# Loading the ranked weights of the limit search ahead of the second attention's weights

## The chip, the cores and the metric

The kernel runs on one core of one Trainium2 chip. The metric is device time in microseconds (us), the median of several executions.

## The reference

Two layers on x, each an attention over a context and a mixture of experts, every one added to x after a layer norm. The second layer's experts use weights that are changed by rank: the smallest 5% by magnitude are raised by 0.8 of themselves, the largest 5% lowered by as much, so the kernel must find the two limits in each of two 128x512 matrices.

```python
x = x + L0_xattn(layernorm(x), ctx, ctx, mask, Wq, Wo, W1, b1, W2, b2, ...)  # 16 heads of 8, then a feed-forward
x = x + L0_ffn(layernorm(x), gate_w, gate_b, expert_w, expert_b)             # top 2 of 8 experts
x = x + L1_xattn(layernorm(x), ctx, ctx, fside, Wq, Wk, Wv, Wo, 16)          # 16 heads of 64, INNER 1024
x = x + L1_ffn(layernorm(x), W1, b1, W2, b2, ln_gamma, ln_beta, Wr, br)      # 8 experts, 7 of them perturbed

def perturb(w):
    a = abs(w); s = sort(a.ravel()); k = int(w.size * 0.1 / 2)
    tier = where(a >= s[n - k], -1, where(a <= s[k - 1], 1, 0))
    return w + 0.8 * w * tier
```

x and ctx are 16 x 64 x 128, float32.

## The kernel before

All 1024 tokens live in SBUF as 8 tiles of 128 (two halves of 4). The work is cut into some 300 named steps, and a table, ORDER, gives the one order in which all engines walk through them: each engine goes down the list, does its part of a step, and waits on semaphores for what the others owe it. So an engine never overtakes inside its own queue: what stands behind a waiting instruction waits too.

Loads are not in that table. SyncE (SP) issues all of them at the start, in the order of the list LOADS, on one queue (L410), each counted on a semaphore named by its first field. The names that matter here:

- `ctx`, `w0`, `x`, `mask`: what the first steps need.
- `w1_qk`: Wo, Wq and Wk of the second attention, 512 KB each, in the tiles wo1, wq1, wk1 (the rows call the buffer raw). The semaphore counts all three, so a step that waits for `w1_qk` waits for the last.
- `ranked`: W1 and W2 of the second layer's experts, laid out for the limit search in ranked_w: each matrix twice, a copy on 32 partitions, 4 transfers of 256 KB.
- `row_b1`, `expert_b`, `ffn0_w`, `expert_w`, `w1_v`, `rows` and others follow.

The first steps in the order are transpose_w0, transpose_ctx, project_k0, fold_weights:qk,0, project_q0:0, fold_weights:qk,1, keys1:0, weight_T:wo1, scores0:0. fold_weights:qk (L1102) multiplies Wk by Wq head by head, so that the second attention's keys need one product only (keys1, L1193). It is the first step on TensorE that waits for `w1_qk`. ScalarE drains each product (L484). scores0 (L1135) belongs to the first attention and needs nothing of `w1_qk`; it stands behind the fold in TensorE's queue all the same.

The limit search is 31 rounds of three steps: decide (VectorE sets the next trial value, L751), sign (ScalarE compares 128x2048 values with it and sums, L575) and a count on TensorE (L1051). decide:0 is the only step that waits for `ranked`: VectorE takes the magnitude of ranked_w in place (L727). sign:0 waits for that, and stands on ScalarE behind the drains of the products before it in the order.

```python
elif step == "fold_weights":
    ps = begin(key)
    wait_loaded(pe, "w1_qk")
...
if r == 0:
    wait_loaded(dve, "ranked")
    magnitude(ranked_w[:], ranked_w[:]).then_inc(sem("keys_ready"), 1)
```

Of the kernel before, what the change touches and what calls it, by code (L numbers as in the profile page):

```python
# [15 lines left out]
P = 128  # L16
# [128 lines left out]
def build(nc, a, out):  # L145
# [29 lines left out]
    with ExitStack() as ctx:  # L175
# [36 lines left out]
        wq1, wk1, wv1, wo1 = (raw1[:, i] for i in range(4))  # L212
# [134 lines left out]
        for name in ("big_filled", "small_filled", "act_drained", "dve_drained"):  # L347
# [13 lines left out]
            ("w0", b_rows[2 * FC + 1:2 * FC + 2], a["L1_ffn_ln_gamma"].rearrange("(c p) -> c p", p=P)),  # L361
            ("w0", b_rows[2 * FC + 2:2 * FC + 3], a["L1_ffn_ln_beta"].rearrange("(c p) -> c p", p=P)),
            ("mask", mask_in[:], a["mask_Bx1xSxS2_bf0"].rearrange("(t b) o s k -> (b o s) t k", b=2)),
            ("w1_qk", wo1[:].rearrange("p h d -> p (h d)"), a["L1_xattn_Wo"]),
            ("w1_qk", wq1[:], a["L1_xattn_Wq"].rearrange("(h p) d -> p h d", p=P)),
            ("w1_qk", wk1[:], a["L1_xattn_Wk"].rearrange("(h p) d -> p h d", p=P)),
            ("ranked", ranked_w[0:32], a["L1_ffn_W1"].rearrange("(p r) f -> p (r f)", p=GROUP)),
            ("ranked", ranked_w[32:64], a["L1_ffn_W1"].rearrange("(p r) f -> p (r f)", p=GROUP)),
            ("ranked", ranked_w[64:96], a["L1_ffn_W2"].rearrange("(p r) f -> p (r f)", p=GROUP)),
            ("ranked", ranked_w[96:128], a["L1_ffn_W2"].rearrange("(p r) f -> p (r f)", p=GROUP)),  # L370
            ("row_b1", row_b1, a["L1_ffn_b1"].partition_broadcast(P)),
            ("expert_b", expert_b[:], a["L0_ffn_expert_b"]),
            ("ffn0_w", w1_0[:], a["L0_xattn_W1"].rearrange("(c p) d -> p c d", p=P)),
# [931 lines left out]
```

## Time and profile before

| | |
|---|---|
| median of 3 runs | 287.2 us (287.12, 291.52, 287.2) |
| the profiled execution | 286.99 us |
| its span, first to last instruction | 285.2 us |
| TensorE (PE) busy | 240.9 us, 84% of the span |
| VectorE (DVE), ScalarE (ACT) busy | 184.8 us and 185.1 us, 65% each |
| GpSimd (POOL) busy | 91.8 us, 32% |
| mean granted clock of TensorE | 0.936 |
| data moved by DMA | 7.70 MB, nearly all in the first 32 us |

Busy shares are averages over stages with different limits; the change concerns the first 22 us. A load's landing is its issue time plus the time to landing that the DMA view gives. A row of the timeline gives start, length, engine, line, what is written from what, and in brackets how long the engine was idle before it and what ended that.

### The profile page before, as it was taken

How to read it: one execution, taken by the hardware profiler on the slowest of the kernel's cores; microseconds unless marked ns; L12 is line 12 of the kernel's file. 1: busy time of each engine (PE TensorE's matmuls, PEld its weight loads, DVE VectorE, ACT ScalarE, POOL GpSimd, SP SyncE). 2: the span in 40 equal slices, each digit the busy share in tenths (PEclk: the TensorE clock that was granted, in tenths of full speed). 3: DMA queues.
4: the chain of work that ended last, by engine and by line, in shares of the span. 5: the costliest groups of instructions: out<-in, count | busy, mean ns of one | idle time of the engine just before them, and what ended most of it. 6: DMA issues, size and time to landing. Idle time of an engine off the chain costs nothing. (4 is left out here: it accounts for less than half of the span.)

```text
span 285.2 us, 4087 instructions
## 1 busy us (share of the span) xinstructions
PE 240.9 (84%) x1456; PEld 144.1 (51%) x1456; DVE 184.8 (65%) x498; ACT 185.1 (65%) x204; POOL 91.8 (32%) x66
## 2 busy tenths in 40 slices
PE   0899999889998999976739999579339999999893
PEld 0554597544757753463214437136322444859483
DVE  3746589678798338787984697955139386824333
ACT  1378677468977858458567899877743358970470
POOL 2257570243422021711152555333102034551100
PEclk9999989999997899999977999969956999999998
DMA  7998200000000000000000000000000000000101
GB/s 175 298 264 167 67 2 0 0 2 0 2 3 0 0 2 0 0 0 3 0 0 0 1 0 2 0 0 5 0 2 0 0 0 2 0 0 2 38 2 37
DMA packets 12906, 7.70 MB, mean 27 GB/s; under 512 B 3003, under 2 KB 12246, under 8 KB 12758
## 3 DMA queue, kind: packets, MB, share of 16 engines
q1 hardware_dynamic: 12886, 7.44, 10.4%
q8 instruction: 12, 0.20, 0.3%
q14 instruction: 8, 0.07, 0.1%
HBM read 6.91 MB, written 0.52 MB: 26 GB/s over the span
## 5 line engine op out<-in xcount | busy, mean ns | idle before, releaser
L575 ACT ACTIVATE below<-ranked_w,trial 128x2048 bf16<-128x2048 f32 (+1 forms) x31 | 61.9, 1997 | 13.6 <-DVE trial L751 13.4
L465 POOL TENSOR_TENSOR work<-work,row_max 128x1024 f32<-128x1024 f32 x16 | 30.6, 1909 | 22.8 <-DVE row_max L701 22.8
L1229 PE MATMUL big<-vo_w,ctx_T 128*64 128x512 f32 x128 | 34.7, 694 | 0.0
L447 POOL TENSOR_TENSOR rstd<-var_eps,half_exp 128x4 f32<-128x4 f32 x12 | 12.1, 1009 | 66.9 <-DVE var_eps L654 66.9
L1193 PE MATMUL big<-ctx_T,qk_w 128*128 128x512 f32 x64 | 33.0, 639 | 0.0
L484 ACT ACTIVATE wide<-big 128x1024 f32<-128x1024 f32 x16 | 16.1, 1022 | 18.6 <-PE big L1229 13.9
L477 POOL TENSOR_TENSOR work<-work,row_inv 128x1024 f32<-128x1024 f32 x8 | 15.3, 1908 | 34.7 <-DVE row_inv L973 34.7
L1051 PE MATMUL small<-signs,groups 128*128 128x1 f32 x62 | 10.8, 244 | 16.8 <-ACT below L575 16.8
L484 ACT ACTIVATE keys<-big 128x1024 f32<-128x1024 f32 x17 | 17.3, 1019 | 10.3 <-PE big L1193 8.2
L1051 PEld LDWEIGHTS small<-signs,groups 128*128 128x128 f32 x62 | 10.4, 206 | 26.7 <-issue 19.8
L472 POOL TENSOR_TENSOR work<-work,gates 128x1024 f32<-128x1024 f32 x8 | 15.5, 1943 | 23.2 <-ACT work L484 23.2
L458 POOL TENSOR_TENSOR wide<-keys,head_mask 128x1024 f32<-128x1024 f32 x8 | 15.1, 1896 | 21.6 <-PE big L1135 14.2
L701 DVE TENSOR_REDUCE row_max<-work 128x16 f32<-128x1024 f32 x16 | 19.5, 1220 | 0.5
L484 ACT ACTIVATE probs_T<-big 128x1024 f32<-128x1024 f32 x16 | 16.0, 1021 | 5.7 <-PE big L1044 5.6
L1229 PEld LDWEIGHTS big<-vo_w,ctx_T 128*64 128x64 f32 x128 | 9.9, 159 | 19.3 <-issue 18.1
L965 DVE TENSOR_REDUCE expert_sum<-work 128x128 f32<-128x1024 f32 x8 | 15.8, 1976 | 3.6 <-POOL work L472 3.5
L1213 PE MATMUL big<-expert_w_T,xn_T 128*128 128x512 f32 x32 | 18.0, 645 | 0.0
L1044 PEld LDWEIGHTS big<-ident,work 128*128 128x128 f32 x128 | 14.9, 148 | 5.5 <-issue 4.7
L494 ACT ACTIVATE work<-work 128x1024 f32<-128x1024 f32 x16 | 16.8, 1051 | 0.9 <-POOL work L465 0.9
L1044 PE MATMUL big<-ident,work 128*128 128x128 f32 x128 | 17.4, 285 | 0.0
L667 DVE TENSOR_SCALAR xn<-xt,moments,rstd 128x128 f32<-128x128 f32 x32 | 13.8, 493 | 4.7 <-POOL rstd L447 4.7
L1193 PEld LDWEIGHTS big<-ctx_T,qk_w 128*128 128x128 f32 x64 | 11.4, 199 | 10.2 <-issue 8.4
(193 smaller groups left out, 456.1 us busy)
## 6 DMA issues: line engine op xcount, KB each, us to landing
ranked_w<-in_L_ffn_W_dram SPq DMA_DIRECT2D x4, 256.0 KB, 6.9
ctx_tok<-in_ctx_dram SPq DMA_DIRECT2D x1, 512.0 KB, 4.2
xt<-in_x_dram SPq DMA_DIRECT2D x1, 512.0 KB, 5.0
raw<-in_L_xattn_Wo_dram SPq DMA_DIRECT2D x1, 512.0 KB, 4.2
raw<-in_L_xattn_Wq_dram SPq DMA_DIRECT2D x1, 512.0 KB, 5.1
raw<-in_L_xattn_Wk_dram SPq DMA_DIRECT2D x1, 512.0 KB, 6.5
w<-in_L_xattn_W_dram SPq DMA_DIRECT2D x2, 256.0 KB, 7.6
expert_w<-in_L_ffn_expert_w_dram SPq DMA_DIRECT2D x1, 512.0 KB, 8.6
```

The lines of the kernel that those rows point to most:

```text
L465: nc.gpsimd.tensor_tensor(buf, buf, by_head(row_max[:, t]), ALU.subtract).then_inc(sem(f"shifted{step[-1]}"), 1)
L472: nc.gpsimd.tensor_tensor(buf, buf, gates[:, t].unsqueeze(2).broadcast_to([P, E, D]), ALU.mult).then_inc(sem("experts_weighed"), 1)
L484: ins = nc.scalar.activation(dst, psum(key)[:] if src is None else src, func, **kw)
L494: nc.scalar.activation(buf, buf, ACT.Exp).then_inc(sem(f"exp{layer}"), 1)
L575: nc.scalar.activation(below[:], searched(r), ACT.Sign, bias=trial[:, r:r + 1], scale=-0.5 / bit_of(r), accum_out=signs[:, r:r + 1]).then_ ...
L701: V.tensor_reduce(row_max[:, t], buf, AX, ALU.max).then_inc(sem(f"max{layer}_ready"), 1)
L965: V.tensor_reduce(expert_sum[:], work_of("experts", t).rearrange("p h k -> p (h k)") .rearrange("p (e d) -> p d e", e=E), AX, ALU.add).the ...
L1044: ins = nc.tensor.transpose(dst[:, j * P:j * P + rows_in], src, ident[0:rows_in, 0:rows_in])
L1051: end(key, nc.tensor.matmul(ps[:, 0:1], groups[:], signs[:, r:r + 1], start=True, stop=True))
L1193: ins = nc.tensor.matmul(ps[:, g], qk_w[:, n[0]], ctx_T[:, g * TC:g * TC + TC], start=True, stop=True)
L1213: ins = nc.tensor.matmul(ps[:, j], xn_T[:, t * P:t * P + P], expert_w_T[:, 4 * j:4 * j + 4].rearrange("p e d -> p (e d)"), start=False, st ...
L1229: ins = nc.tensor.matmul(ps[KEYS * h2:KEYS * h2 + KEYS, j], ctx_T[:, at:at + KEYS], heads_j, start=True, stop=True)
```

## The change

The four `ranked` transfers move ahead of the three `w1_qk` transfers in LOADS. Nothing else is touched: the same bytes, the same shapes, the same waits.

```diff
             ("mask", mask_in[:], a["mask_Bx1xSxS2_bf0"].rearrange("(t b) o s k -> (b o s) t k", b=2)),
-            ("w1_qk", wo1[:].rearrange("p h d -> p (h d)"), a["L1_xattn_Wo"]),
-            ("w1_qk", wq1[:], a["L1_xattn_Wq"].rearrange("(h p) d -> p h d", p=P)),
-            ("w1_qk", wk1[:], a["L1_xattn_Wk"].rearrange("(h p) d -> p h d", p=P)),
             ("ranked", ranked_w[0:32], a["L1_ffn_W1"].rearrange("(p r) f -> p (r f)", p=GROUP)),
             ("ranked", ranked_w[32:64], a["L1_ffn_W1"].rearrange("(p r) f -> p (r f)", p=GROUP)),
             ("ranked", ranked_w[64:96], a["L1_ffn_W2"].rearrange("(p r) f -> p (r f)", p=GROUP)),
             ("ranked", ranked_w[96:128], a["L1_ffn_W2"].rearrange("(p r) f -> p (r f)", p=GROUP)),
+            ("w1_qk", wo1[:].rearrange("p h d -> p (h d)"), a["L1_xattn_Wo"]),
+            ("w1_qk", wq1[:], a["L1_xattn_Wq"].rearrange("(h p) d -> p h d", p=P)),
+            ("w1_qk", wk1[:], a["L1_xattn_Wk"].rearrange("(h p) d -> p h d", p=P)),
             ("row_b1", row_b1, a["L1_ffn_b1"].partition_broadcast(P)),
```

On SyncE, in the middle of the list of loads (raw is the buffer of Wo, Wq and Wk, keys that of row_b1), the difference is this:

```order
 L410 DMA mask_in<-in_mask_Bx1xSxS_bf_dram 128x8x64
+L410 DMA ranked_w<-in_L_ffn_W_dram 32x2048 x4
 L410 DMA raw<-in_L_xattn_Wo_dram 128x1024
 L410 DMA raw<-in_L_xattn_Wq_dram 128x8x128
 L410 DMA raw<-in_L_xattn_Wk_dram 128x8x128
-L410 DMA ranked_w<-in_L_ffn_W_dram 32x2048 x4
 L410 DMA keys<-in_L_ffn_b_dram 128x512
```

The four transfers of `ranked` go out before the three of `w1_qk`; what stands ahead of the seven and behind them keeps its place.

On ScalarE the queue is the same before and now. Here is the stretch from the drain of project_k0 to the first comparison of the search (below, signs):

```order
L484 ACTIVATE keys<-big 128x1024 [waits big_filled]
L484 ACTIVATE qk_w<-big 128x2x4x128 [waits big_filled]
L484 ACTIVATE keys<-small 128x512 [waits small_filled]
L484 ACTIVATE qk_w<-big 128x2x4x128 [waits big_filled]
L484 ACTIVATE keys<-big 128x1024 [waits big_filled]
L484 ACTIVATE ctx_tok<-big 128x1024 [waits big_filled]
L575 ACTIVATE below,signs<-ranked_w,trial 128x2048 [waits keys_ready]
```

Nothing moved there: the comparison stands behind the drains of fold_weights:qk,0, project_q0:0, fold_weights:qk,1, keys1:0 and weight_T:wo1, the five products that TensorE makes from the first fold on.

## Rows read from the trace of the kernel before

**Rows 1.** The page: busy tenths of TensorE and VectorE, and GB/s, in 40 slices.

```profile
PE   0899999889998999976739999579339999999893
DVE  3746589678798338787984697955139386824333
...
GB/s 175 298 264 167 67 2 0 0 2 0 2 3 0 0 2 0 0 0 3 0 0 0 1 0 2 0 0 5 0 2 0 0 0 2 0 0 2 38 2 37
```

**Rows 2.** Timeline, VectorE (DVE), 12 to 22 us.

```profile
13.59 1.12 DVE L667 TENSOR_SCALAR xn<-xt,moments,rstd 128x128 f32<-128x128 f32 x4 [1.13 <-POOL rstd L447]
18.39 2.42 DVE L727 TENSOR_SCALAR ranked_w<-ranked_w 128x2048 int32<-128x2048 int32 x1 [3.68 <-DMA ranked_w<-in_L_ffn_W_dram]
20.84 0.15 DVE L759 TENSOR_SCALAR doubled<-trial 128x1 f32<-128x1 f32 x1
21.95 1.23 DVE L697 SCALAR_TENSOR_TENSOR work<-big,mask_add 128x1024 f32<-128x1024 f32 x1 [0.95 <-PE big L1135]
```

**Rows 3.** Timeline, ScalarE (ACT), 20 to 24 us.

```profile
20.95 1.02 ACT L484 ACTIVATE ctx_tok<-big 128x1024 f32<-128x1024 f32 x1
21.85 2.00 ACT L575 ACTIVATE below<-ranked_w,trial 128x2048 bf16<-128x2048 uint16 x1
```

**Rows 4.** Timeline, TensorE (PE), 12 to 22 us.

```profile
12.36 2.48 PE L1072 MATMUL big<-ctx_T,wq_T 128*128 128x512 f32 x4 [0.25 <-ACT ctx_T L484]
14.77 1.16 PE L1102 MATMUL big<-raw 64*128 64x128 f32 x16
...
20.80 1.09 PE L1135 MATMUL big<-wide,keys 64*64 64x512 f32 x8
```

**Rows 5.** Timeline, SP's queue of DMA issues (L410), 5 to 12 us.

```profile
5.41 0.39 SPq L410 DMA_DIRECT2D mask_in<-in_mask_Bx1xSxS_bf_dram  x1
5.84 0.58 SPq L410 DMA_DIRECT2D raw<-in_L_xattn_Wo_dram  x1
6.47 0.43 SPq L410 DMA_DIRECT2D raw<-in_L_xattn_Wq_dram  x1
6.94 0.58 SPq L410 DMA_DIRECT2D raw<-in_L_xattn_Wk_dram  x1
7.56 3.87 SPq L410 DMA_DIRECT2D ranked_w<-in_L_ffn_W_dram  x4
```

**Rows 6.** DMA issues: count, KB each, us from issue to landing; ranked_w's is the last.

```profile
mask_in<-in_mask_Bx1xSxS_bf_dram SPq DMA_DIRECT2D x1, 64.0 KB, 3.4
raw<-in_L_xattn_Wk_dram SPq DMA_DIRECT2D x1, 512.0 KB, 6.5
ranked_w<-in_L_ffn_W_dram SPq DMA_DIRECT2D x1, 256.0 KB, 7.3
raw<-in_L_xattn_Wv_dram SPq DMA_DIRECT2D x1, 512.0 KB, 9.6
```

**Rows 7.** Last issue of ranked_w, and that of Wv, in the queue.

```profile
11.01 0.42 SPq L410 DMA_DIRECT2D ranked_w<-in_L_ffn_W_dram  x1
...
13.76 2.66 SPq L410 DMA_DIRECT2D raw<-in_L_xattn_Wv_dram  x1
```

**Rows 8.** Windows: engines' busy us, granted clock, DMA share, GB/s (last).

```profile
8.00:12.50 4.50, 3.97 (x17) 3.04 (x18) 3.77 (x19) 1.90 (x6) 1.03 (x1) 1.00 1.09 355
12.50:18.00 5.50, 5.50 (x38) 2.99 (x38) 1.12 (x4) 2.89 (x4) 3.04 (x3) 1.00 1.02 214
...
22.00:30.00 8.00, 8.00 (x52) 4.03 (x52) 5.41 (x6) 6.78 (x7) 7.12 (x4) 1.00 0.79 168
30.00:40.00 10.00, 10.00 (x98) 7.47 (x96) 7.59 (x14) 6.17 (x7) 6.69 (x5) 1.00 0.04 11
```

**Rows 9.** Waits of TensorE over the span: us in total, times, longest.

```profile
PE small L1051 <- ACT below L575: 16.8, 11, 2.5
PE small L1044 <- DMA b_rows<-in_L_ffn_ln_beta_dram: 8.3, 1, 8.3
PE small L1044 <- DVE xn L667: 7.7, 4, 3.5
```

**Rows 10.** Windows around pauses of TensorE: PE busy first, granted clock third last.

```profile
129.20:131.20 2.00, 0.00 (x0) 0.03 (x1) 1.11 (x9) 2.00 (x3) 0.80 (x1) 1.00 0.01 4
...
181.60:184.40 2.80, 0.35 (x2) 0.30 (x2) 2.68 (x4) 1.49 (x3) 1.00 (x2) 0.94 0.00 0
184.60:190.40 5.80, 3.35 (x12) 2.01 (x14) 4.12 (x9) 4.02 (x4) 3.27 (x2) 0.50 0.00 0
```

**Rows 11.** Timeline, TensorE: the same 16 matmuls of 512 columns twice.

```profile
188.31 4.92 PE L1229 MATMUL big<-vo_w,ctx_T 128*64 128x512 f32 x16
...
250.18 3.60 PE L1229 MATMUL big<-vo_w,ctx_T 128*64 128x512 f32 x16
```

## The prediction

> **What bounds the kernel now.** The page's slices come first [rows 1]: TensorE is the fullest engine and has work in nearly every slice from the second on, and the DMA rate is high in the first four slices only. So the loads can matter at the start and nowhere else, and the reader should go to the first 22 us. Next I read VectorE's timeline [rows 2]: the magnitude of ranked_w starts at 18.39 us after 3.68 us of waiting for its load. That is the wait that the order of loads makes. Is it on the path? What comes after it tells: the magnitude ends at 20.81, the small doubling at 20.99, and VectorE then waits another 0.95 us for TensorE's first scores. ScalarE reads the magnitudes first in sign:0 at 21.85, with no wait named, right behind the drain that began at 20.95 and took 1.02 [rows 3]. So the search starts when ScalarE is free, 1.04 us after its keys are ready. The 3.68 us are covered by TensorE's chain from the fold to scores0:0.
>
> That chain is the bound here [rows 4]. The fold starts at 14.77, as project_k0 runs out (12.36 + 2.48 = 14.84), and scores0:0 at 20.80. No row of its matmuls between the two names a wait. From 22 to 40 us TensorE is busy 18.00 of 18 us [rows 8]: whatever delays it here isn't made good there.
>
> **The change part by part.** What it removes: up to 3.68 us of VectorE's wait, worth nothing by the reading above. VectorE gets to the magnitude at 14.71 (13.59 + 1.12 [rows 2]), does it by about 17.1, and waits for scores0:0.
>
> What it moves: three transfers behind four others. Landings before are issue plus time to landing [rows 5 to 7]: the mask 5.41 + 3.4 = 8.8, Wk 6.94 + 6.5 = 13.4, the last of ranked_w 11.01 + 7.3 = 18.3. This last agrees with the 18.39 at which VectorE starts. The three of w1_qk (1.57 MB) thus take 4.6 us after the mask's landing, the four of ranked_w (1.05 MB) another 4.9 us. The reader should note that the smaller group is the slower one: the rate falls from 355 to 214 GB/s when its turn comes [rows 8]. In the new order, with the same bytes in the same shapes on one queue, the four land at about 8.8 + 4.9 = 13.7 and Wk at 13.7 + 4.6 = 18.3. TensorE's fold waits for Wk. With the 0.1 us that VectorE took from landing to start it begins at 18.4 instead of 14.77: **3.6 us later**.
>
> This is the term that decides, so both ends of it. The low end lets the slow rate vanish: all 2.62 MB at 355 GB/s from 8.0 us end at 15.4, and a landing follows the data by 0.9 (Wk's share of the data was through at about 12.5, where the rate changes, and Wk landed at 13.4): 16.3, or 1.6 us. The high end adds the 0.6 us by which such a sum may miss, half of what one ranked transfer takes (4.9/4): 4.2 us. I take 3.6, since the two groups' times are both measured, one behind the other, and the sum needs nothing but their exchange.
>
> SP's queue: Wo, Wq and Wk are now issued behind four issues that took 3.87 us together, 2.47 of it a hold in the first; without the hold they cost 4 x 0.42 = 1.7 us. So Wk's issue ends between 9.2 and 11.4 instead of 7.52. Its data have their turn only after 13, so nothing comes of it. The loads behind the seven see the same bytes ahead of them. The one that is needed soon is Wv, landing at 13.76 + 9.6 = 23.4 [rows 6, 7], wanted by a TensorE step that now also comes 3.6 us later.
>
> What queues behind the new wait: on TensorE project_q0:0, the second fold, keys1:0, Wo's transposes, scores0:0 and all the rest; on ScalarE the drains of these and sign:0; on VectorE the first scores. GpSimd has two key expansions that do not need the fold, and must then wait for scores0:0 to free its buffer. So no engine can run ahead by more than a step or two, and the shift passes on whole. Later waits of TensorE, 16.8 us for the search's comparisons and 7.7 us for norms [rows 9], are for steps that are shifted as well.
>
> The sum: 286.99 + 3.6 = 290.6 us against the profiled execution, 290.8 against the median of 287.2, which lies 0.2 above it.
>
> **The rivals.** *The clock falls too, and the kernel ends slower by over 2%.* TensorE now pauses from 14.84 to 18.4, 3.6 us. A pause of 2.0 us at 129 us kept the clock at 1.00; in a stretch with only two one-column matmuls from 181.6 on it fell to 0.50, that is 1.2 GHz, before 184.6, and was still there at 190.4 [rows 10]. What that costs: the same 16 matmuls took 4.92 us from 188.31 on and 3.60 at full clock [rows 11], 1.3 us more for the 2.1 us that they spent at half. The matmuls that follow the fold are as dense; I take 1.3 us, and 2.1 for a stretch at half that is over half as long again. Hence 290.8 + 1.3 to 2.1 = 292.1 to 292.9; 2% is 292.9, and it is passed if Wk lands 0.6 us late besides. Against it: pauses near 3.6 us with nothing in them don't occur behind the start, and 3.6 us lies between the two cases.
>
> The Trainium skill, TensorE: Matmul & The Clock Gate, section HAM oscillation, describes this very pattern: groups of matmuls that wait for a load in between start each time at half rate. By the rows that would be the 292.1 to 292.9 above; whether this single pause suffices no run here shows yet.
>
> *The transfers overlap.* If the queue works on w1_qk in the half that ranked_w leaves unused, Wk lands at 16.3 to 16.6 and the time is 287.2 + 1.6 = 288.8. For it: the DMA share stays at 1.02 while the rate is 214 [rows 8], so engines are held up rather than out of work. Against it: that same share says they have no time for other packets.
>
> *Not slower.* The search runs ahead and pays the shift back. Were sign:0 to start when its keys are ready, at 17.1 instead of 21.85, the 16.8 us that TensorE waits for comparisons in 11 places would shrink, and 3.6 us of them would make 287.2. It decides at one point: whether ScalarE can reach sign:0 before the folds' drains. Its queue has five drains ahead of it, all from products behind the fold, so it cannot, unless the order in which the engines work isn't the order in the table.
>
> **How the numbers follow.** Fold later by 3.0 to 4.2 us, clock as before: 55%, 290.2 to 291.4, likeliest **290.8**. The same with the clock lost: 27%, 292.1 to 292.9 and, with a late landing, up to 293.5; about 7 of the 27 lie above 292.9. Overlap: 12%, 288.8. Not slower: 6%, 287.2 or a little below. The range of 8 in 10 runs from 288.4 to 292.9: it leaves out the not-slower case and the late end of the clock's. A measurement of this kernel tells about 2% from no change, here 281.5 to 292.9. Faster by over 2% has no mechanism: 1%. Slower by over 2%: 8%. Within: 91%.
>
> **What the profile after would show.** VectorE's magnitude starts at about 14.7 with no wait for a DMA, or a short one. TensorE's first fold names a DMA wait on raw of about 3.5 us and starts at 18.4; scores0:0 starts at 24.4 and sign:0 at 25.5. The rate of 214 GB/s stands near 8 to 13 us, that of 355 behind it. The rest of the timeline is the old one, 3.6 us later. Wrong I would be if Wk landed before 16.5, if the granted clock fell in or right behind the pause, or if a wait further down came out shorter by the shift.

## The result and the profile after

The changed kernel takes 289.32 us against 287.02, the medians of 22 executions each. Some executions of either kernel are disturbed and several us longer, and without these the ratio is 1.0065 (95% interval 1.0041 to 1.009): 1.9 us longer, between 1.2 and 2.6. The forecast was 290.8, 3.6 longer. The direction was right and the size too large. The changed kernel's first profile is of an execution of 296.27 us, so the rows of after are those of a second profile of the same kernel (e1 below), whose execution took 288.31 us.

The page's slices, TensorE and GB/s:

```profile
PE   0779999979997999977739999759619999999893
...
GB/s 178 259 354 154 23 0 2 0 2 0 2 4 0 2 0 0 0 0 3 0 0 0 0 1 2 0 0 3 1 0 2 0 0 2 0 0 2 38 2 37
```

TensorE is less full in the second and third slice than in [rows 1], the high DMA rate stands a slice later, and the rest is the old picture. VectorE's timeline, 12 to 26 us, answers [rows 2]:

```profile
13.75 1.11 DVE L667 TENSOR_SCALAR xn<-xt,moments,rstd 128x128 f32<-128x128 f32 x4 [1.13 <-POOL rstd L447]
14.90 1.23 DVE L727 TENSOR_SCALAR ranked_w<-ranked_w 128x2048 int32<-128x2048 int32 x1
...
24.26 1.23 DVE L697 SCALAR_TENSOR_TENSOR work<-big,mask_add 128x1024 f32<-128x1024 f32 x1 [7.95 <-PE big L1135]
```

The wait for ranked_w is gone (3.68 us before), and the wait for the first scores has grown from 0.95 to 7.95 us. ScalarE's timeline answers [rows 3]:

```profile
23.25 1.02 ACT L484 ACTIVATE ctx_tok<-big 128x1024 f32<-128x1024 f32 x1
24.16 2.00 ACT L575 ACTIVATE below<-ranked_w,trial 128x2048 bf16<-128x2048 uint16 x1
```

The keys are ready at 16.1, yet sign:0 starts at 24.16 (21.85 before), still right behind the drain of weight_T:wo1. TensorE's timeline answers [rows 4]:

```profile
12.97 2.08 PE L1072 MATMUL big<-ctx_T,wq_T 128*128 128x512 f32 x4 [0.35 <-ACT ctx_T L484]
17.07 1.16 PE L1102 MATMUL big<-raw 64*128 64x128 f32 x16 [2.02 <-DMA raw<-in_L_xattn_Wk_dram]
...
23.10 1.09 PE L1135 MATMUL big<-wide,keys 64*64 64x512 f32 x8
```

The fold names a DMA wait on raw, starts at 17.07 instead of 14.77 and hands its 2.3 us on to scores0:0 (20.80 before). The queue's issues and the DMA view (its last figure is us from issue to landing) answer [rows 5 to 7]:

```profile
5.46 0.40 SPq L410 DMA_DIRECT2D mask_in<-in_mask_Bx1xSxS_bf_dram  x1
...
7.44 0.42 SPq L410 DMA_DIRECT2D ranked_w<-in_L_ffn_W_dram  x1
...
8.85 0.65 SPq L410 DMA_DIRECT2D raw<-in_L_xattn_Wk_dram  x1
```

```profile
mask_in<-in_mask_Bx1xSxS_bf_dram SPq DMA_DIRECT2D x1, 64.0 KB, 3.5
ranked_w<-in_L_ffn_W_dram SPq DMA_DIRECT2D x1, 256.0 KB, 5.6
raw<-in_L_xattn_Wk_dram SPq DMA_DIRECT2D x1, 512.0 KB, 8.2
```

Issue plus time to landing: the mask 9.0, the last of ranked_w 13.0, Wk 17.05. So ranked_w took 4.1 us behind the mask instead of the 4.9 of before, and w1_qk 4.0 behind ranked_w instead of 4.6 behind the mask. Wk was forecast for 18.3. The windows answer [rows 8]; the last column is GB/s, and the two rates have changed places:

```profile
8.00:12.50 4.50, 3.61 (x16) 2.99 (x16) 3.77 (x20) 1.28 (x5) 1.03 (x1) 1.00 1.00 218
12.50:18.00 5.50, 3.13 (x21) 1.73 (x20) 2.62 (x7) 1.84 (x3) 2.82 (x2) 1.00 1.10 358
```

The Trainium skill, SBUF — State Buffer, section Door 1, gives a transfer to 32 partitions half the ports; the trace agrees in direction in either order, 218 to 358 being 0.61.

TensorE's longest kind of wait in [rows 9], for the search's comparisons, is now this:

```profile
PE small L1051 <- ACT below L575: 16.0, 10, 2.5
```

It was 16.8 us in 11 places: 0.8 us given back at most, so the search doesn't run ahead.

One chance effect stands in the way when two single profiles are compared. Windows of 40 to 45 us, before and then after, granted clock third last:

```profile
40.00:45.00 5.00, 5.00 (x33) 5.00 (x33) 3.94 (x13) 3.87 (x7) 1.26 (x1) 0.66 0.02 3
```

```profile
40.00:45.00 5.00, 4.93 (x46) 4.88 (x46) 4.19 (x14) 4.58 (x6) 3.57 (x2) 1.00 0.01 3
```

In the profile of before the clock stood at half, 1.2 GHz, for 3.4 us of this window, in that of after it did not, and the two differ in the same way at other places further down. So the same steps are 2.3 us late before 40 us, 1.1 from 50 to 93 us and between 0.4 and 2.8 behind that, and the two profiled executions lie 1.3 us apart. It is no effect of the change: in a third profile of each kernel the clock fell near there in both (0.50 before from 40 to 45 us, 0.66 after from 42 to 47), and in a second one of before it did not.

One pair of profiles is free of it. The third profile of the changed kernel (e11 below) lost as much time to the clock as that of before, and in the same places. ScalarE's last comparison in before, then its first and its last in e11:

```profile
207.93 2.00 ACT L575 ACTIVATE below<-ranked_w,trial 128x2048 bf16<-128x2048 f32 x1 [0.79 <-DVE trial L751]
```

```profile
24.26 2.00 ACT L575 ACTIVATE below<-ranked_w,trial 128x2048 bf16<-128x2048 uint16 x1
...
210.40 2.00 ACT L575 ACTIVATE below<-ranked_w,trial 128x2048 bf16<-128x2048 f32 x1 [0.79 <-DVE trial L751]
```

The first comparison is 2.41 us late, the last 2.47, all 31 of them between 2.36 and 2.48, and the executions, 289.48 and 286.99 us, lie 2.49 apart. The fold is 2.41 late there (17.18). With the clock alike, its delay reaches the end whole.

### The profile page after: what moved, and what is told of

Its sections match the earlier page's. It is cut to its first block and busy times, and to the rows that moved or that the text cites. A ratio compares the mean times of both kernels' runs of the same rounds, so it can differ in the third digit from the quotient of the medians.

```text
span 294.5 us, 4087 instructions
## 1 busy us (share of the span) xinstructions
PE 248.6 (84%) x1456; PEld 149.2 (51%) x1456; DVE 183.6 (62%) x498; ACT 185.1 (63%) x204; POOL 92.2 (31%) x66
## 5 line engine op out<-in xcount | busy, mean ns | idle before, releaser
L575 ACT ACTIVATE below<-ranked_w,trial 128x2048 bf16<-128x2048 f32 (+1 forms) x31 | 61.9, 1997 | 13.9 <-DVE trial L751 13.7
L1229 PE MATMUL big<-vo_w,ctx_T 128*64 128x512 f32 x128 | 34.0, 683 | 0.0
L1193 PE MATMUL big<-ctx_T,qk_w 128*128 128x512 f32 x64 | 34.0, 657 | 0.0
L484 ACT ACTIVATE wide<-big 128x1024 f32<-128x1024 f32 x16 | 16.2, 1023 | 18.2 <-PE big L1229 13.5
L1051 PEld LDWEIGHTS small<-signs,groups 128*128 128x128 f32 x62 | 11.1, 219 | 25.1 <-issue 22.5
L484 ACT ACTIVATE probs_T<-big 128x1024 f32<-128x1024 f32 x16 | 16.1, 1024 | 6.6 <-PE big L1044 6.5
L1213 PE MATMUL big<-expert_w_T,xn_T 128*128 128x512 f32 x32 | 19.7, 700 | 0.0
L1229 PEld LDWEIGHTS big<-vo_w,ctx_T 128*64 128x64 f32 x128 | 9.9, 160 | 18.6 <-issue 17.4
L697 DVE SCALAR_TENSOR_TENSOR work<-big,mask_add 128x1024 f32<-128x1024 f32 x8 | 9.8, 1222 | 13.7 <-PE big L1135 13.3
L1149 PEld LDWEIGHTS small<-raw,probs_T 128*128 128x128 f32 x128 | 16.9, 211 | 2.3 <-issue 2.3
L494 ACT ACTIVATE work<-work 128x1024 f32<-128x1024 f32 x16 | 16.8, 1051 | 1.0 <-POOL work L465 0.9
```

The source lines that it names most:

```text
L484: ins = nc.scalar.activation(dst, psum(key)[:] if src is None else src, func, **kw)
L494: nc.scalar.activation(buf, buf, ACT.Exp).then_inc(sem(f"exp{layer}"), 1)
L575: nc.scalar.activation(below[:], searched(r), ACT.Sign, bias=trial[:, r:r + 1], scale=-0.5 / bit_of(r), accum_out=signs[:, r:r + 1]).then_ ...
L1051: end(key, nc.tensor.matmul(ps[:, 0:1], groups[:], signs[:, r:r + 1], start=True, stop=True))
L1149: ins = nc.tensor.matmul(ps[:, h * 2 * VW:(h + 1) * 2 * VW], probs_of(0, t)[:, h], values[:, :, h], start=True, stop=True)
L1193: ins = nc.tensor.matmul(ps[:, g], qk_w[:, n[0]], ctx_T[:, g * TC:g * TC + TC], start=True, stop=True)
```

## Experiments

Two theories stood at the start. **Passed on whole**: the fold waits for Wk, and the later fold is the later end. **Given back**: some of it is lost in covers further down or gained by the earlier search. Beside them, why was Wk sooner than the sum: **H1**, the group right behind the mask and the six tiny loads pays for them, whichever it is; **H2**, in the old order the slow packets of ranked_w held up Wk already.

**e1, the changed kernel again.**

> The changed kernel once more, for a profile in which the later clock is that of most runs. Theory A (the fold's delay is passed on whole; its size was mis-sized because Wk lands at 17.2 and not at 18.3): the first fold starts 2.2 to 2.6 us later than before, scores0:0 by as much if the clock holds in the pause, and the time is 289.2 to 289.6 against 287.0. Theory B (the delay is 2.5 us, but part of it is made good behind scores0:0): scores0:0 is 2.4 us late or more and the stages behind it are late by less, the time 288.0 to 288.8. Theory C (the pause itself costs clock): the granted clock falls to 0.50 within 4 us of the pause and scores0:0 is 4 us late, as in the first profile.

Measured: 290.58 us against 286.89, ratio 1.0095 (1.006 to 1.013), 2.7 us longer; its interval and that of the result overlap between 1.7 and 2.6 us. Its profile is the one above.

**e2, the wait without the loads.** The old order of loads; the fold also waits for ranked_w.

```diff
                     wait_loaded(pe, "w1_qk")
+                    if n == ("qk", 0):
+                        wait_loaded(pe, "ranked")
```

> The kernel before with its old order of loads; the first fold waits for the ranked weights too, so it starts at about 18.4 instead of 14.77, 3.6 us later, with no load moved. Theory A: the time is 3.6 us above before, 290.5 to 290.8 (ratio 1.0125), about 1.5 times the cost of the change. Theory B: under 2 us above before. Theory C: 3.6 us and a further 1 to 2 us in the runs in which the clock falls, 291.5 to 292.5.

Measured: 292.24 us, ratio 1.0166 (1.0124 to 1.0209), 4.8 us longer. TensorE's timeline, and two windows of the same profile:

```profile
18.46 2.08 PE L1104 MATMUL big<-raw 64*128 64x128 f32 x16 [3.56 <-DMA ranked_w<-in_L_ffn_W_dram]
20.47 2.07 PE L1079 MATMUL small<-xn_T,wq_T 128*128 128x512 f32 x2
...
27.08 1.09 PE L1137 MATMUL big<-wide,keys 64*64 64x512 f32 x8
```

```profile
17.00:22.00 5.00, 3.54 (x18) 2.31 (x18) 2.58 (x2) 1.02 (x1) 2.79 (x2) 0.52 1.10 307
22.00:26.00 4.00, 4.00 (x21) 2.52 (x21) 0.00 (x0) 1.62 (x2) 0.00 (x0) 0.74 0.78 124
```

The fold is 3.7 us late and scores0:0 6.3: the pause of 3.56 us took the clock down, and that alone cost 2.6 us, the first fold lasting 2.08 us instead of 1.16. This is the clock rival as written, at a higher price than its 1.3 to 2.1. One of the executions compared took 289.23, three 292.0 to 292.3: the rival is not certain at this length of pause. Both the delay and the clock's loss reach the end: beside e1, whose clock behind 40 us behaves alike, sign:0 is 3.98 us later, the last comparison 3.99, and the execution 3.96 (292.27 and 288.31).

**e3, the pause filled with empty work.** The changed kernel, and two throwaway matmuls of four passes in all ahead of the fold's wait; their result is overwritten.

```diff
                     ps = begin(key)
+                    if n == ("qk", 0):
+                        for _ in range(2):
+                            nc.tensor.matmul(ps[:, 0], wq0_T[:], ctx_T[:, 0:TC], start=True, stop=True)
                     wait_loaded(pe, "w1_qk")
```

> The changed kernel with two more matmuls of 128x512 (their product is overwritten) on TensorE between project_k0 and the first fold, so that 1.7 us of the pause is filled; the fold still waits for Wk and starts at the same time. Theories A and B: the time of the changed kernel within 0.3 us. Theory C: the clock no longer falls behind the pause; scores0:0 comes 1 to 2 us sooner than in the changed kernel's disturbed profile, and the median is 0.5 to 1.5 us below the changed kernel's.

Measured: 288.61 us, ratio 1.0066 (1.004 to 1.0092). The fold started at 17.15 after a wait of only 0.51 us, with the clock at 1.00 from 12.5 to 22 us. The ratio's interval overlaps that of the changed kernel, so by time alone the clock's share in the result can't be told from nothing. What it does show: with no pause to speak of, the late fold still costs 1.9 us.

**Does the changed kernel lose its clock in the pause?** Its first profile, that of the execution of 296.27 us, says yes, in a window and in TensorE's timeline:

```profile
18.00:21.00 3.00, 3.00 (x12) 1.27 (x12) 0.00 (x0) 1.15 (x2) 2.18 (x2) 0.50 1.13 356
```

```profile
17.25 1.58 PE L1102 MATMUL big<-raw 64*128 64x128 f32 x16 [1.95 <-DMA raw<-in_L_xattn_Wk_dram]
...
24.85 1.09 PE L1135 MATMUL big<-wide,keys 64*64 64x512 f32 x8
```

There the fold was 2.5 us late and scores0:0 4.05, so the clock took 1.6 us. The profile of e1, with a pause as long, and that of e11 (the changed kernel a third time, one execution) say no, at a granted clock of 1.00 from 12.5 to 22 us:

> The changed kernel a third time, for the landings and the clock in the pause. Wk lands at 16.9 to 17.3 and the fold starts 0.05 us behind it. If the clock falls in the pause, scores0:0 is 4 us later than in the kernel before and the time near 290.8; if not, 2.0 to 2.4 us and 287.7 to 288.9.

```profile
17.18 1.16 PE L1102 MATMUL big<-raw 64*128 64x128 f32 x16 [2.27 <-DMA raw<-in_L_xattn_Wk_dram]
```

e11's execution took 289.48 us, 0.6 above the range forecast for a clock that holds; it lost its clock near 45 us instead. So a pause of 2 us is followed by half clock in one of three profiles, and the one is that of the execution of 296.27 us. Of the executions of e1 that were compared, five lie at 287.7 to 288.9 and four at 290.6 to 291.1. Whether these four lost the clock in the pause was not seen: their mean granted clock, 0.937, is also that of e11, which kept it there.

**e4, e13, e14, half of the move.** Two of the four ranked transfers ahead of w1_qk, two behind.

```diff
+            ("ranked", ranked_w[0:32], a["L1_ffn_W1"].rearrange("(p r) f -> p (r f)", p=GROUP)),
+            ("ranked", ranked_w[32:64], a["L1_ffn_W1"].rearrange("(p r) f -> p (r f)", p=GROUP)),
             ("w1_qk", wo1[:].rearrange("p h d -> p (h d)"), a["L1_xattn_Wo"]),
...
             ("w1_qk", wk1[:], a["L1_xattn_Wk"].rearrange("(h p) d -> p h d", p=P)),
-            ("ranked", ranked_w[0:32], a["L1_ffn_W1"].rearrange("(p r) f -> p (r f)", p=GROUP)),
-            ("ranked", ranked_w[32:64], a["L1_ffn_W1"].rearrange("(p r) f -> p (r f)", p=GROUP)),
             ("ranked", ranked_w[64:96], a["L1_ffn_W2"].rearrange("(p r) f -> p (r f)", p=GROUP)),
```

> Two of the four ranked transfers go ahead of the second attention's weights, two behind. By the landings after the change (four ranked transfers 5.0 us, then the three others 4.0 us) Wk lands at 8.1 + 2.5 + 4.0 = 14.7, where project_k0 ends. Theory A: the fold starts at 14.8 to 15.2 and the time is 287.0 to 287.4. By the landings before the change (4.9 and 4.6 us) Wk would land at 15.9 and the time would be 288.1. Theory C: no pause over 1.2 us, the clock holds.

Measured: 286.89 us, ratio 0.999 (0.9967 to 1.0013): no change. In its one profile, of an execution of 292.47 us, Wk landed at 16.26 and the fold started at 16.26, 1.5 us late, which speaks against passing on whole. Hence two more profiles of the same kernel:

> The kernel with two ranked transfers moved, for a second profile. If its first profile was typical, Wk lands at 16.0 to 16.4 and the fold starts 1.2 to 1.6 us later than in the kernel before, which has to show behind 45 us as well unless the clock makes it good. If that landing was an exception, Wk lands at 14.7 to 15.3 and the fold starts by then; this is what its unchanged time speaks for.

> The same kernel once more, for the spread of Wk's landing between executions: within 0.3 us of the look before it in both readings.

The first fold in e13, then in e14:

```profile
18.20 1.16 PE L1102 MATMUL big<-raw 64*128 64x128 f32 x16 [3.40 <-DMA raw<-in_L_xattn_Wk_dram]
```

```profile
14.95 1.16 PE L1102 MATMUL big<-raw 64*128 64x128 f32 x16 [0.28 <-DMA raw<-in_L_xattn_Wk_dram]
```

With loads split like this Wk's landing isn't one number: 14.9, 16.3 and 18.2 in three executions, where the whole move gave 16.9 to 17.2 five times and the old order 13.4 to 14.4 six times. The time went with it: 290.13 us for the fold at 18.20, 286.73 for that at 14.95. But the 3.4 us are not the 3.25 of the folds alone. In e13 the clock also fell behind the pause (0.68 from 20 to 25 us, 1.00 in e14), so sign:0 comes 4.8 us behind e14's; 1.2 of that went where e14's clock fell from 40 to 45 us (0.66, and 1.00 in e13). So the pair agrees with passing on and does not test it by itself. The executions of e4 that were compared took 284.5 to 287.6, the range of e14 and not of e13; that the fold was early in them is inferred, and why the landing scatters is open.

**e6, what the cover of the search is worth.** The old order, with ranked_w behind Wv.

```diff
-            ("ranked", ranked_w[0:32], a["L1_ffn_W1"].rearrange("(p r) f -> p (r f)", p=GROUP)),
...
             ("w1_v", wv1[:], a["L1_xattn_Wv"].rearrange("(h p) d -> p h d", p=P)),
+            ("ranked", ranked_w[0:32], a["L1_ffn_W1"].rearrange("(p r) f -> p (r f)", p=GROUP)),
...
```

> The kernel before with the ranked weights moved the other way, behind the four loads that follow them up to Wv (1.77 MB). They land at about 23.5, the magnitude runs from 23.6 to 26.0 and now stands on the path of the first scores on VectorE. Theory A: the wait for the ranked weights was covered by 1.0 us in the kernel before, so 26.0 in place of 20.8 costs 5.2 - 1.0 = 4.2 us: 291.0 to 291.4 (ratio 1.0145). If the search's start had no cover, 5.2 us. Wk, now followed by other loads than the ranked ones, lands by the same queue at 13.4 if a landing depends on what stands ahead only, and sooner, at 12.9 to 13.1, if the large packets behind it held it up.

Measured: 290.25 us, ratio 1.0107 (1.0047 to 1.0167), 3.1 us longer where 4.2 was expected. VectorE's timeline:

```profile
24.61 1.23 DVE L727 TENSOR_SCALAR ranked_w<-ranked_w 128x2048 int32<-128x2048 int32 x1 [9.50 <-DMA ranked_w<-in_L_ffn_W_dram]
```

sign:0 came at 25.86, 4.0 us late, with 4.17 us of ScalarE's idle time before it; the steps behind it were 2.7 to 2.8 late. The keys were ready 5.0 us late (25.84). So the load of ranked_w has about 1 us of cover at sign:0, a further 1.2 us are made good before the second comparison, and the rest is a cost: there was nothing to gain by loading it sooner, and there is something to lose by loading it much later. The fold stood at 14.50. With no ranked_w packet behind them the three of w1_qk landed no sooner (13.4), which speaks against H2.

**e7, the pause filled with work.** The changed kernel; transpose:attn0,1 and project_q0:1, which otherwise come later, ahead of the fold.

```diff
-    norm:attn0,1 project_k0 fold_weights:qk,0 decide:0 ...
+    norm:attn0,1 project_k0 transpose:attn0,1 project_q0:1 fold_weights:qk,0 decide:0 ...
```

> The changed kernel's loads, with the transposes and the query product of the first attention's second half (2.2 us of TensorE's work that stood near 42 us) put between project_k0 and the first fold. Theory A: the pause of 2.0 to 2.4 us is used, the stages behind 45 us come when they came before, and the time is 286.8 to 287.3, against 288.9 to 289.7 for the changed kernel. Theory C (the pause costs by the clock alone): 288 to 288.5, as with the two empty matmuls.

Measured: 288.2 us, ratio 1.0055 (1.002 to 1.009). The forecast of 286.8 to 287.3 was missed. The fold comes at 17.69, behind project_q0:1, which itself waits 1.21 us for ScalarE's drain; scores0:0 is 2.9 us late against before. What came back is best read beside e1, whose clock behaves alike up to 85 us: sign:0 comes 0.6 us later than in e1, and from 59 us on the comparisons come 0.3 sooner. So 0.9 us came back where the two steps used to stand, and some 2 us of the fold's delay stayed, which agrees with the measured 1.6 (0.6 to 2.6). The ratio's interval overlaps those of the changed kernel.

**e8, the fold's other bound.** The old order of loads; the context's transposes and project_k0 earlier on TensorE.

```diff
-    norm_stats:attn0,0 transpose_w0 transpose_ctx expand_mask norm:attn0,0 norm_stats:attn0,1 transpose:attn0,0
-    norm:attn0,1 project_k0 fold_weights:qk,0 ...
+    norm_stats:attn0,0 transpose_ctx transpose_w0 expand_mask norm:attn0,0 norm_stats:attn0,1 project_k0
+    transpose:attn0,0 norm:attn0,1 fold_weights:qk,0 ...
```

> The kernel before with its loads, and the context's transposes ahead of the small weights' and project_k0 ahead of the transposes of x on TensorE and ScalarE. The context lands at 5.0, so TensorE no longer waits for the small weights until 8.3 with everything behind it. Theory A with the sign turned: the fold is bound by Wk, which lands at 13.5, starts 1.2 us sooner than 14.8, and the whole of that is gained: 285.6 to 286.0 (ratio 0.996). Theory B: half of it or nothing.

Measured: 285.89 us, ratio 0.9978 (0.9951 to 1.0006), no difference that can be told. The forecast time was met, but not for its reason, and that is luck: the fold starts 0.4 us sooner and not 1.2. TensorE's timeline:

```profile
9.79 3.78 PE L1072 MATMUL big<-ctx_T,wq_T 128*128 128x512 f32 x4 [0.68 <-ACT b_cols L484]
13.36 1.06 PE L1044 MATMUL small<-ident,xn 128*128 128x128 f32 x4
14.35 1.72 PE L1102 MATMUL big<-raw 64*128 64x128 f32 x16
```

Wk lands at 13.96, and the fold names no wait: it starts when the transposes of x end, behind a project_k0 that began earlier but took 3.78 us. The fold itself took 1.72 us instead of 1.16, and sign:0 comes 0.14 us later than before.

**e9 and e10, the tiny loads moved away.** e9 is e8 with the six loads of gate_w and b_rows behind expert_w, and a step of their own for their transposes. e10 is e9 with ranked_w ahead of w1_qk: the change of this study, without tiny loads ahead of the seven.

```diff
             ("w0", wo0[:], a["L0_xattn_Wo"]),
-            ("w0", gate_w[:], a["L0_ffn_gate_w"]),
...
             ("expert_w", expert_w[:], a["L0_ffn_expert_w"].rearrange("e o d -> o e d")),
+            ("small_rows", gate_w[:], a["L0_ffn_gate_w"]),
...
```

> On top of the context-first kernel (old order of w1_qk and ranked), the six loads of gate weights and bias rows, a few KB in all, go behind the expert weights, and their transposes are a step of their own near 41 us. Theory H1 (the queue's poor rate between 7 and 8.5 us, 180 to 205 GB/s, comes with these small loads and is what the first group behind them pays for): w1_qk now follows full loads, takes 4.0 to 4.3 us, Wk lands at 11.0 to 12.0, the last ranked load at 16.0 to 16.5. Theory H2 (w1_qk takes 4.7 to 5.0 us because the ranked packets stand right behind it): Wk lands at 12.3 to 13.0. Theory A: the fold starts at Wk's landing or at the end of project_k0, whichever is later, 12.0 to 12.6, and 2.2 to 2.8 us are gained whole: 284.0 to 284.8 (ratio 0.991).

> The same with the change on top: ranked ahead of w1_qk. H1: without the small loads ahead the order no longer changes when the last of the seven lands; Wk lands when the last ranked load landed in the pair's other kernel, within 0.3 us, at 16.0 to 16.5. H2: it lands 0.9 to 1.4 us sooner than that. Theory A: the time is above the pair's other kernel by the difference of their folds, 3.5 to 4.3 us by H1, 3.0 or less by H2.

e9 took 285.84 us, ratio 0.9953 (0.9922 to 0.9983), 0.5 to 2.2 us less than the kernel before and the only version here that the interval tells from it as faster. The forecast of 284.0 to 284.8 was missed, and since e9 also has e8's order, what the tiny loads alone are worth in time isn't separated. e10 took 289.42 and 290.61, 3.6 and 4.8 us more than e9, where H1 wanted 3.5 to 4.3. The windows from 7 to 8.5 us of four kernels tell H1: before, e1, e6, e9.

```profile
7.00:8.50 1.50, 0.22 (x1) 0.25 (x2) 1.39 (x9) 0.00 (x0) 0.00 (x0) 1.00 1.06 189
```

```profile
7.00:8.50 1.50, 0.00 (x0) 0.00 (x0) 1.25 (x8) 0.00 (x0) 0.00 (x0) 1.00 1.27 280
```

```profile
7.00:8.50 1.50, 0.08 (x1) 0.11 (x2) 1.30 (x9) 0.00 (x0) 0.00 (x0) 1.00 1.06 204
```

```profile
7.00:8.50 1.50, 0.69 (x2) 0.29 (x2) 1.22 (x8) 1.23 (x3) 0.00 (x0) 1.00 0.97 343
```

Where w1_qk stands right behind the tiny loads the queue moves 189 to 204 GB/s in that stretch (180 to 241 in six profiles); without tiny loads 343, in a stretch that lies later in w1_qk's turn, since e9 issues it 2 us sooner. Where ranked_w stands behind them, whose own rate is 218, it moves 280 (243 to 286 in five profiles): nothing is lost. Then the last of the seven, its issue and its DMA view, in e9 and then in e10:

```profile
9.66 0.42 SPq L411 DMA_DIRECT2D ranked_w<-in_L_ffn_W_dram  x1
```

```profile
ranked_w<-in_L_ffn_W_dram SPq DMA_DIRECT2D x1, 256.0 KB, 7.4
```

```profile
7.83 1.20 SPq L411 DMA_DIRECT2D raw<-in_L_xattn_Wk_dram  x1
```

```profile
raw<-in_L_xattn_Wk_dram SPq DMA_DIRECT2D x1, 512.0 KB, 9.3
```

That is 17.06 and 17.13. Without the tiny loads the order of the two groups doesn't move the end of the seven, in one execution each; with them it moved it from 18.3 to 17.05, and from 18.3 to 18.9 in three profiles of before to 16.9 to 17.2 in the five with the whole move. In that H1 holds, and H2, which wanted Wk in e10 0.9 to 1.4 us sooner than e9's last ranked load, falls. Wk's own landing in e9 doesn't fit H1: it was expected at 11 to 12 and came at 12.46, 4.9 us behind the mask's (7.6), which is what H2 had said for e9. TensorE's timeline in e9, then in e10:

```profile
8.74 3.78 PE L1078 MATMUL big<-ctx_T,wq_T 128*128 128x512 f32 x4 [0.54 <-ACT wo_T L485]
...
13.09 1.16 PE L1108 MATMUL big<-raw 64*128 64x128 f32 x16
```

```profile
17.18 2.08 PE L1108 MATMUL big<-raw 64*128 64x128 f32 x16 [4.11 <-DMA raw<-in_L_xattn_Wk_dram]
```

In e9 the fold is 1.7 us earlier than before, waits for no load and is bound by project_k0 and the transposes. In e10 it is 4.1 us later than in e9 and runs at half clock (0.50 from 18 to 21 us).

**e5 and e12, the kernel before again**, one execution each (291.42 and 293.09 us), for the scatter of the landings and not for their times.

> The kernel before once more, for a second profile. Theory A (what the change costs is the fold's delay, passed on whole): the fold starts at 14.7 to 14.9 again, Wk lands at 13.3 to 13.6. Theory B (part of the delay is made good near 41 us, where the first profile of before shows half clock and the changed kernel's shows none): if the fall of the clock at 40.7 us belongs to the kernel before, it is there again, at 39.5 to 42; if it is chance, it is not.

> The kernel before a third time. Its last ranked load lands at 18.2 to 18.9, 1.2 to 1.8 us behind the changed kernel's Wk; the fold starts at 14.5 to 15.2, when project_k0 ends, with no wait for a load. The fall of the clock near 41 us is there or not, by chance: with it the time is 286.9 to 287.5, without it 286.0 to 286.9.

Their folds start at 15.14 and 14.53, with Wk at 14.4 and 13.9 and the last of ranked_w at 18.9 and 18.6. The mean start of before is 14.81 (14.77, 15.14, 14.53), of the changed kernel 17.17 (17.25, 17.07, 17.18).

## Why the prediction was right in direction and wrong in size

**Not the bound: the wait for ranked_w.** Right. Its 3.68 us vanished and nothing got shorter by it; sign:0 stayed behind ScalarE's drains.

**The chain from the fold.** Right. The fold is the first to wait for w1_qk, and its delay is scores0:0's and sign:0's delay, 2.3 us each in e1's profile.

**The size of the delay.** Here the prediction failed, in this sentence: "I take 3.6, since the two groups' times are both measured, one behind the other, and the sum needs nothing but their exchange." The fold came 2.35 us later in the mean of three profiles each, between the 1.6 of the low end and the 3.6. The groups' times were not their own. The exchanged seven ended sooner: at 18.3, 18.9 and 18.6 in the three profiles of before, at 17.2, 17.05 and 17.1 in those of the changed kernel, 1.5 us in the mean. The term that was mis-sized is that of w1_qk: behind the mask it took 4.6, 6.2 and 5.2 us, behind ranked_w 4.1, 4.0 and 4.0. The times of ranked_w, 4.9, 4.5 and 4.7 us standing second and 5.0, 4.1 and 4.2 standing first, don't tell a difference; they are counted from the mask's landing, which itself scatters between 8.1 and 9.0. That the time which w1_qk loses in the first place comes with the six tiny loads ahead of it is shown by e9 and e10: without them the whole difference between the orders was gone (17.06 and 17.13). How they slow the group behind them is open. From the windows shown, 1.5 us at 343 GB/s instead of 189 to 204 are 0.21 to 0.23 MB, or 0.6 to 0.7 us at 343; the rest has not been itemised.

**Passed on whole.** Right. In the pair with like clocks, before and e11, 2.41 us at the fold are 2.49 at the end, and the mean of 2.35 lies in both measured intervals (1.2 to 2.6 and 1.7 to 3.7). e2 adds a wait alone: its scores0:0 is 4.0 us behind that of e1, 27.08 and 23.10, and so is its end. What doesn't fit by itself is e4's unchanged time beside its profiled fold at 16.26; it fits if its other executions were like e14, which was not seen.

**The clock.** The rival was real and not the rule here. It was written for a pause of 3.6 us; the pause became 2.0. The clock fell in one of three profiles of the changed kernel, that of the execution of 296.27 us (price 1.6 us), and in e2, e10 and e13 in or behind pauses of 3.4 to 4.1 us (price in e2 2.6). The price was set too low. It was read from matmuls said to have spent 2.1 us at half clock, but the window in [rows 10] only ends at 190.4: the granted clock is 0.50 still from 190.4 to 190.9 and 0.98 behind that, so it was 2.6 us. And in e2 the clock stood at 0.52 from 17 to 22 us and at 0.74 from 22 to 26. The pattern is the one that the Trainium skill describes in TensorE: Matmul & The Clock Gate, section HAM oscillation; the trace agrees for the longer pauses, and for 2 us in one execution and not in two.

**Overlap.** Its landing, 16.3 to 16.6, and its 288.8 us were nearer to the result than the forecast, and it is for this rival that the range of 8 in 10 reached down far enough. That is luck, for its reason is not what happened: with w1_qk second the rate was 218 while ranked_w had its turn and 358 after it, so nothing overlapped.

**Not slower.** Fell: the search started 2.3 us later, and TensorE's waits for it shrank by 0.8 at most.

## What to carry to other kernels

How long a group of loads takes is a matter of its place in the queue too: before two groups are exchanged on paper, look at the rate in the first microsecond of each, and at what tiny loads stand ahead. A load that ends a wait on one engine is worth nothing while another chain ends later; ask first who reads the result and what that reader is doing. Moving the tiny loads out of the way and bringing forward work whose inputs are there gained 1.4 us here (0.5 to 2.2), more than any of the other orders of the large ones that were tried. And before two single profiles are subtracted, lay the same steps side by side over the whole span: a delay that changes on the way is the clock's doing as well.

## What the hardware showed unexpectedly

VectorE's magnitude of ranked_w, the same instruction on the same 128x2048 elements, took 2.42 us before [rows 2] and 1.23 us after. In the first case GpSimd was expanding keys, in the second it was idle until 16.20. GpSimd's timeline before:

```profile
15.97 3.75 POOL L458 TENSOR_TENSOR wide<-keys,head_mask 128x1024 f32<-128x1024 f32 x2 [2.42 <-ACT keys L484]
```

It ends at 19.72, and the magnitude at 20.81, which is 1.23 us after 19.58: it looks as if it had begun only when GpSimd was done. Other profiles bear this out. VectorE's magnitude and GpSimd's expansion in e12, then in e14:

```profile
18.70 1.86 DVE L727 TENSOR_SCALAR ranked_w<-ranked_w 128x2048 int32<-128x2048 int32 x1 [3.50 <-DMA ranked_w<-in_L_ffn_W_dram]
```

```profile
15.73 3.75 POOL L458 TENSOR_TENSOR wide<-keys,head_mask 128x1024 f32<-128x1024 f32 x2 [1.67 <-ACT keys L484]
```

```profile
17.46 1.33 DVE L727 TENSOR_SCALAR ranked_w<-ranked_w 128x2048 int32<-128x2048 int32 x1 [2.38 <-DMA ranked_w<-in_L_ffn_W_dram]
```

```profile
15.81 4.73 POOL L458 TENSOR_TENSOR wide<-keys,head_mask 128x1024 f32<-128x1024 f32 x2 [1.88 <-ACT keys L484]
```

In before, e2, e5 and e12 the magnitude started at four different times and took 2.42, 2.42, 2.17 and 1.86 us, and ended 1.08 to 1.09 us behind GpSimd's expansions each time. In e8 it started at 18.60, GpSimd being done at 18.47, and took 1.23. In e14, and in e4, it was GpSimd that took longer: 4.73 us for two expansions instead of 3.75, with the magnitude at 1.33 and 1.28. The Trainium skill, SBUF — State Buffer, section SBUF: two separate sides, says that the two engines share a pair of ports which, for some of VectorE's operations, one holds for a whole instruction while the other is blocked; these rows agree with it. So the 2.4 us that the prediction allowed for the magnitude were partly a wait, which changed nothing there.

project_k0 ran at low speed at the very start, 3.78 us for four matmuls of 512 columns in e9, with the granted clock of the windows at 1.00 there, and 1.96 to 3.30 in the 13 profiles where it starts between 12.1 and 13.0 us. At the start the duration of like matmuls tells more than the granted clock of the windows.

The fall of the clock near 41 us came and went between executions of one kernel and is worth about 1.2 us (the delay of after against before, 2.31 us ahead of it and 1.09 behind): two single profiles can differ by that much for no reason in the code.
